# Eight PSUM banks split five to three between attention scores and everything else, with a new order of the operations

**Trace summary.** The page is one execution under the profiler, slowest core; times in us unless marked ns, Lnnn a source line. Parts: engine busy times, 40 slices in busy tenths (PEclk is TensorE's granted clock), DMA queues, the critical chain, the costliest instruction groups (busy, mean ns, idle before and its releaser), DMA issues.

```text
span 1330.6 us, 29798 instructions
## 1 busy us (share of the span) xinstructions
PE 1137.1 (85%) x10369; PEld 760.9 (57%) x10369; DVE 871.4 (65%) x1970; ACT 602.2 (45%) x1700; POOL 365.1 (27%) x289
## 2 busy tenths in 40 slices
PE   3668999988957999988977699998896689999888
PEld 2335666765623676566543366766564346676655
DVE  6774668765477466886456747777746656687764
ACT  2523655553342356555235255555523426554541
POOL 2342353200034434320002462240002334423000
PEclk9777999999986799999997799989997869998999
DMA  8500000001200000000110000000021000000001
GB/s 130 116 0 9 1 2 2 2 2 37 69 1 8 1 2 2 2 1 2 56 50 1 8 2 1 2 2 1 10 64 34 1 8 2 2 2 1 2 21 60
DMA packets 45307, 24.02 MB, mean 18 GB/s; under 512 B 20704, under 2 KB 43560, under 8 KB 45136
## 3 DMA queue, kind: packets, MB, share of 16 engines
q1 hardware_dynamic: 40880, 20.31, 6.5%
q10 hardware_dynamic: 4272, 1.70, 0.5%
HBM read 20.93 MB, written 1.40 MB: 17 GB/s over the span
## 4 chain that ended last, share of the span: by engine, by line
PE 59%; issue 20%; DVE 18%; POOL 2%; ACT 1%; DVEq 1%; DMA 0%; SPq 0%; POOLq 0%; ACTq 0%
PE bank L1204 48%; PE bank L1251 8%; DVE arena L898 2%; DVE probT L703 2%; DVE rk L824 1%; PE bank L1312 1%; DVE nmax L771 1%; DVE rk L825 1%; POOL og L555 1%; POOL og L553 1%; DVE kmask L881 1%; DVE qs L587 1%; DVE rs L619 0%; PE bank L1306 0%; DVE rs L618 0%
## 5 line engine op out<-in xcount | busy, mean ns | idle before, releaser
L1086 ACT ACTIVATE prob<-bank,nmax 128x128 f32<-128x128 f32 (+3 forms) x512 | 263.4, 529 | 115.7 <-DVE nmax L771 67.3
L1204 PE MATMUL bank<-arena 32*128 32x384 f32 (+3 forms) x3328 | 273.1, 467 | 39.8 <-DVE arena L898 32.6
L771 DVE TENSOR_REDUCE nmax<-bank 128x1 f32<-128x128 f32 (+2 forms) x384 | 171.9, 505 | 110.1 <-PE bank L1204 108.1
L1204 PEld LDWEIGHTS bank<-arena 32*128 32x128 f32 x3328 | 156.5, 196 | 134.9 <-issue 54.7
L1251 PE MATMUL bank<-cst,prob 128*128 128x128 f32 x1280 | 179.2, 281 | 23.8 <-ACT prob L1086 19.0
L1042 ACT ACTIVATE probT<-bank 128x512 f32<-128x512 f32 x176 | 101.8, 599 | 171.4 <-PE bank L1251 171.4
L1251 PEld LDWEIGHTS bank<-cst,prob 128*128 128x128 f32 x1280 | 145.2, 143 | 55.1 <-ACT prob L1086 40.5
L553 POOL TENSOR_TENSOR og<-og 128x512 f32<-128x512 f32 x16 | 20.3, 1266 | 440.6 <-DVE og L729 266.0
L1204 PE MATMUL bank<-xnT,wexp 128*128 128x512 f32 x256 | 115.6, 594 | 0.5
L703 DVE COPY probT<-bank 128x512 f32<-128x512 f32 x144 | 95.8, 684 | 17.7 <-PE bank L1251 17.7
L1204 PE MATMUL bank<-probT,arena 128*32 128x128 f32 x2560 | 92.2, 288 | 16.6 <-DVE probT L703 16.6
(11 more groups left out here) (267 smaller groups left out, 1754.9 us busy)
## 6 DMA issues: line engine op xcount, KB each, us to landing
wexp<-L_ffn_kernel_gating_EDF SPq DMA_DIRECT2D x32, 128.0 KB, 2.2
wexp<-L_ffn_kernel_up_EDF SPq DMA_DIRECT2D x32, 128.0 KB, 2.2
wexp<-L_ffn_kernel_down_EFD SPq DMA_DIRECT2D x32, 128.0 KB, 2.1
bias<-ext_dram SPq DMA_DIRECT2D x8, 256.0 KB, 10.8
xs<-x_next ACTq DMA_DIRECT2D x4, 256.0 KB, 2.7
out<-x SPq DMA_DIRECT2D x4, 256.0 KB, 3.5
wwink<-L_attn_w_wink SPq DMA_DIRECT2D x3, 256.0 KB, 4.8
wselk<-L_attn_w_selk SPq DMA_DIRECT2D x3, 256.0 KB, 4.7
```

What stands on the lines that cost most here:

```text
L771: ins = dve.tensor_reduce(nmax[:, r, k:k + 1], bank[r][:, c0:c0 + w], AX_X, ALU.max, negate=True)
L1086: ins = act.activation(prob[:, r, c0:c0 + w], bank[r][:, c0:c0 + w], ACT.Exp, bias=nmax[:, r, k:k + 1], accum_out=sums[:, g % 2, a, q, r:r ...
L1204: return pe.matmul(out, l, r, start=start, stop=stop, skip_group_check=True)
```

**Starting point.**

| | before |
|---|---|
| median of 3 runs | 1333.3 us (1332.45 to 1333.51) |
| the profiled execution's own time | 1332.37 us |
| its span in the profile | 1330.6 us |
| mean granted TensorE clock | 0.919 of full speed |
| TensorE matmul busy | 1137.1 us, 85% |
| VectorE busy | 871.4 us, 65% |
| ScalarE busy | 602.2 us, 45% |
| GpSimd busy | 365.1 us, 27% |

**Computes.**

```python
x  = x + L0_attn(layernorm(x)) + L0_ffn(layernorm(x))       # first layer, quantized FFN
xn = layernorm(x)
nq, ckv = rms(xn @ w_cq) * g_qnorm, rms(xn @ w_ckv) * g_kvnorm
q  = concat(nq @ w_dq_nope, rope(nq @ w_dq_rope))           # 16 heads, 32 + 64
k1 = concat(ckv @ w_dk_nope, rope(xn @ w_krope) / 16);  v1 = ckv @ w_dv
sel = xn at the 32 tokens with the largest xn @ w_imp
ks = concat of sel @ w_selk with its rope part turned;  vs = sel @ w_selv
kw = concat of xn @ w_wink with its rope part turned;   vw = xn @ w_winv
a1 = softmax(causal(q k1^T / sqrt(96))) v1
a2 = softmax(q ks^T / sqrt(96)) vs                          # 32 selected keys, no mask
a3 = softmax(causal(q kw^T / sqrt(96))) vw
x  = x + (g0*a1 + g1*a2 + g2*a3) @ w_proj + moe(xn)         # 8 experts, top 2
```

**Modification.** The scores go round through five banks: the n-th score block of the batch uses bank n mod 5. All other results go round through the three remaining banks. The scores of a window now wait for the first three exponentials of the window before, and no longer for all four. The maxima have two sets of columns, taken in turn by window. ORDER and END have other orders; the operations in them are the same, but which of VectorE and ScalarE makes a copy out of PSUM changes for some. In a group VectorE now makes 13 of the 20 transposed copies and ScalarE 7 (before 9 and 11), all five cPV are on VectorE, and cQA, cQB, cKA, cKN1, cV1 and cAV2 are on ScalarE, cKN3 on VectorE.

```diff
--- before.py
+++ after.py
@@ -55,6 +55,8 @@
 NW = len(WINDOWS)
 NH = NW * GH
 N_, A_, B_ = 0, 1, 2
+SCORES = 5
+RING1 = 8 - SCORES
 
 
 E = 8
@@ -87,13 +89,26 @@
 
 
 ORDER = {
-    "pe": ["S PV- REP1 AV2- T0 T1 REP0", "S T3- T2- QA KA KB T1 PV- T2 T0", "S PROJ T3- KN1 QB KN3 PV- T1 T2",
-           "S T3- T0- S2 T0 PV- T1", "S V3 T2- T3- V1 PV- QN TP2 T1 T0 T2 T3"],
-    "dve": ["rec M0 M1 M2 cPV- M3 mREP1 cAV2- C1 C0 mREP0", "M0 M1 cQA M2 C2- M3 cKA cKB", "M0 M1 C3- M2 cPROJ M3",
-            "cKN1 cQB M0 M1 M2 M3 C0- S2max S2sum", "M0 M1 C3- C2- M2 M3 cV1 cPV- cQN cTP2 C1 C3"],
-    "act": ["cf E0 E1 E2 E3", "C3- E0 E1 E2 E3 C0 cPV- C2 C1", "E0 E1 E2 E3 C2 cPV- cKN3 C1",
-            "C3- E0 E1 E2 E3 S2exp C0 cPV- C1", "cV3 E0 E1 E2 E3 C2 C0"],
-    "pool": ["", "mix", "ropeK", "ropeQ", ""],
+    "pe": ["S T3- T0- AV2- PV- REP1 T0 REP0 T1",
+           "S KA T3- T2- KB PV- T0 QA T1",
+           "S T2- T3- PROJ PV- KN3 QB T0 T1",
+           "S T2- T3- S2 PV- T1",
+           "S KN1 T0- T2- V3 T3- QN PV- TP2 V1 T2 T1"],
+    "dve": ["rec M0 C0- M1 M2 cPV- mREP1 M3 C1 mREP0",
+            "M0 M1 M2 C3- cKB cPV- M3 C0 C1",
+            "M0 C3- M1 cPROJ M2 cPV- cKN3 C0 M3",
+            "M0 M1 M2 C3- S2max M3 cPV-",
+            "S2sum M0 M1 C0- C2- C3- M2 cQN cPV- cTP2 M3 C1 C2"],
+    "act": ["cf C3- E0 cAV2- E1 E2 C0 E3 cKA",
+            "E0 C2- E1 E2 E3",
+            "cQA C2- E0 E1 E2 cQB E3 C1",
+            "C2- E0 E1 E2 S2exp E3 C1 cKN1",
+            "E0 cV3 E1 E2 E3 cV1"],
+    "pool": ["",
+             "mix",
+             "ropeK",
+             "ropeQ",
+             ""],
 }
 
 EXTRA = {
@@ -110,9 +125,9 @@
     "pool": "ropeK ropeR",
 }
 END = {
-    "pe": "PV- REP1 REP0 AV2- PROJ XQ",
-    "dve": "rec mREP1 mREP0 cAV2- cPROJ",
-    "act": "cf cPV- cXQ",
+    "pe": "T0- T3- AV2- PV- REP0 REP1 PROJ XQ",
+    "dve": "rec C3- cAV2- cPV- mREP0 mREP1 cPROJ",
+    "act": "cf C0- cXQ",
     "pool": "mix",
 }
 BY_WINDOW = "S PV cPV".split() + [k + str(r) for k in "METC" for r in range(GH)]
@@ -329,7 +344,7 @@
         c2 = sb("c2", [P, 16])
         og2 = sb("og2", [P, S])
         square = og2[:, :].rearrange("p (t n) -> p t n", t=TT)
-        nmax = sb("nmax", [P, 4, 2])
+        nmax = sb("nmax", [P, 2 * GH, 2])
         prob = sb("prob", [P, GH, 512])
         probT = sb("probT", [P, GH, 512])
         sums = sb("sums", [P, 2, 2, TT, GH])
@@ -371,7 +386,7 @@
         STARTED = """exp_done ring_act x1_part dn_ready""".split()
 
         def use(key):
-            return bank[4 + USES.index(key) % 4]
+            return bank[SCORES + USES.index(key) % RING1]
 
         def filled(key, b, also=None):
             n = max(USES.index(k) for k in (key, also) if k)
@@ -395,6 +410,9 @@
 
         def exps(b, g, u):
             return s["exp_done"], FIRST + b * NG * NH + GH * (g * NW + u)
+
+        def score_bank(g, u, r):
+            return bank[(GH * (g * NW + u) + r) % SCORES]
 
         def before(g, u):
             n = g * NW + u - 1
@@ -765,10 +783,10 @@
                 n = b * NG * NH + GH * (g * NW + u) + r
                 dve.wait_ge(s["s_ready"], n + 1)
                 if len(WINDOWS[u]) == 2 and WINDOWS[u][0][3] == WINDOWS[u][1][3]:
-                    ins = dve.tensor_reduce(nmax[:, r, :], bank[r][:, :].rearrange("p (k n) -> p k n", k=2), AX_X, ALU.max, negate=True)
+                    ins = dve.tensor_reduce(nmax[:, (g * NW + u) % 2 * GH + r, :], score_bank(g, u, r)[:, :].rearrange("p (k n) -> p k n", k=2), AX_X, ALU.max, negate=True)
                 else:
                     for k, (_, _, c0, w) in enumerate(WINDOWS[u]):
-                        ins = dve.tensor_reduce(nmax[:, r, k:k + 1], bank[r][:, c0:c0 + w], AX_X, ALU.max, negate=True)
+                        ins = dve.tensor_reduce(nmax[:, (g * NW + u) % 2 * GH + r, k:k + 1], score_bank(g, u, r)[:, c0:c0 + w], AX_X, ALU.max, negate=True)
                 ins.then_inc(s["max_ready"], 1)
 
             def turn_first_queries(b, st):
@@ -995,13 +1013,14 @@
 
 
                 last = OPS["dve"]["end"]
-                assert [k[0] for k in last] == ["rec", "mREP1", "mREP0", "cAV2", "cPROJ"], last
+                assert [k[0] for k in last] == ["rec", "C3", "cAV2", "cPV", "mREP0", "mREP1", "cPROJ"], last
                 weights(NG - 1, b)
+                copies(last[1], b, st, None)
                 fuses(0, 0)
-                for key in last[1:4]:
+                for key in last[2:6]:
                     copies(key, b, st, None)
                 fuses(1, 1)
-                copies(last[4], b, st, None)
+                copies(last[6], b, st, None)
                 dve.wait_ge(*read(("PROJ", NG - 1), b))
                 add_expert(0, 0)
                 with dve.Fori(1, E // 2) as e2:
@@ -1083,8 +1102,8 @@
                 if (g, u) != (0, 0):
                     act.wait_ge(*filled((f"T{r}",) + before(g, u), b))
                 for k, (a, q, c0, w) in enumerate(WINDOWS[u]):
-                    ins = act.activation(prob[:, r, c0:c0 + w], bank[r][:, c0:c0 + w], ACT.Exp,
-                                         bias=nmax[:, r, k:k + 1], accum_out=sums[:, g % 2, a, q, r:r + 1])
+                    ins = act.activation(prob[:, r, c0:c0 + w], score_bank(g, u, r)[:, c0:c0 + w], ACT.Exp,
+                                         bias=nmax[:, (g * NW + u) % 2 * GH + r, k:k + 1], accum_out=sums[:, g % 2, a, q, r:r + 1])
                 ins.then_inc(s["exp_done"], 1)
 
             def weights(g, b):
@@ -1187,10 +1206,10 @@
                         act.activation(esg[:, f, :], bank[f][:, :], ACT.Silu).then_inc(s["esg_done"], 1)
 
                 last = OPS["act"]["end"]
-                assert [k[0] for k in last] == ["cf", "cPV", "cXQ"], last
+                assert [k[0] for k in last] == ["cf", "C0", "cXQ"], last
                 weights(NG - 1, b)
+                copies(last[1], b)
                 silu(0)
-                copies(last[1], b)
                 silu(1)
                 copies(last[2], b)
                 with act.Fori(2, E) as e:
@@ -1232,7 +1251,7 @@
                 ps = use(key)
                 n = USES.index(key)
 
-                after = USES[n - 4:n - 3] if n >= 4 else []
+                after = USES[n - RING1:n - RING1 + 1] if n >= RING1 else []
                 if kind == "PV":
                     after = after + [(f"T{r}", g, key[2]) for r in range(GH)] + [("V3" if key[2] < 2 else "V1", g)]
                 elif kind == "AV2":
@@ -1322,7 +1341,8 @@
 
             def scores(g, u, b):
 
-                pe.wait_ge(*exps(b, g, u))
+                n = FIRST + b * NG * NH + GH * (g * NW + u)
+                pe.wait_ge(s["exp_done"], n if g == u == 0 else n - 1)
                 if u == 0:
                     if g == 0:
                         pe.wait_ge(s["q_turned"], b + 1)
@@ -1340,10 +1360,10 @@
                         for r in range(GH):
                             rows = slice(32 * r, 32 * r + 32)
                             keys = (k1 if a == 0 else kw)(g, x)
-                            mm(bank[r][:, c0:c0 + w], q1(g, x)[rows, q * P:(q + 1) * P], keys[rows, 0:w], x == N_ and c0 == 0, False)
+                            mm(score_bank(g, u, r)[:, c0:c0 + w], q1(g, x)[rows, q * P:(q + 1) * P], keys[rows, 0:w], x == N_ and c0 == 0, False)
                 tiles = [(c0 + w) // P - 1 for _, _, c0, w in WINDOWS[u]]
                 for r in range(GH):
-                    out = b4[r][:, tiles[0]:tiles[-1] + 1:max(tiles[-1] - tiles[0], 1), :]
+                    out = b4[(GH * (g * NW + u) + r) % SCORES][:, tiles[0]:tiles[-1] + 1:max(tiles[-1] - tiles[0], 1), :]
                     mm(out, ident_b[:, :], bc(mask_b[:, :].rearrange("p (a n) -> p a n", a=1), [P, len(tiles), P]), False, True).then_inc(s["s_ready"], 1)
 
             pe.wait_ge(s["xq_ready"], 1)
@@ -1484,11 +1504,13 @@
 
 
                 last = OPS["pe"]["end"]
+                for key in last[:2]:
+                    fills(key, b)
                 gate_up(0, 0)
-                for key in last[:4]:
+                for key in last[2:6]:
                     fills(key, b)
                 gate_up(1, 1)
-                for key in last[4:]:
+                for key in last[6:]:
                     fills(key, b)
                 for w in reads(last, b):
                     pe.wait_ge(*w)
```

**Forecast.** The prediction took TensorE to set the pace in the second group and sought the gain in the third and last: 2.4 + 1.0 - 0.8 = 2.6 us a batch, 10.4 us over four batches, so 1323 us, between 1303 and 1345.

**Effect.** New time over old: 1.0068, so slower.

The kernel after takes 1340.8 us (1337.1 to 1348.0, six runs) against 1332.9 us (1330.8 to 1333.5, six runs) of before: a ratio of 1.0068, with a 95% interval of 1.0042 to 1.0094. The profiled execution of after took 1340.69 us.

What follows compares the result with a forecast made beforehand.

Steps and rivals of the forecast that it cites:

- All three terms of the prediction's sum: Per batch: 2.4 us won in the third group, 1.0 us in the last, 0.8 us lost to the three-bank ring.
- The 2.4 us for the third group: Third group: half of its 4.84 us excess returns, as GpSimd starts ahead and meets fewer router comparisons; 2.4 us a batch.
- The 1.0 us for the fourth group: Last group, 3.4 us wait for an exponential: fifth score bank starts the next scores one exponential earlier; 1.0 us a batch.
- The 0.8 us for the short ring: Three banks let TensorE run only two fills ahead of the copies: one more 0.82 us wait, 0.8 us a batch.
- TensorE sets the pace in the second group: Second group: TensorE is busy 45.78 of 46.48 us, so the change cannot win more than 0.7 us there.
- The score banks bind nothing today: Other side: none of the 3.4 us returns; one 0.82 us wait in each of 16 groups, 13 us, 1346 us; slower 0.33.

**Why the prediction was wrong.**

The prediction said 1323 us, faster; the kernel took 1340.8 us, slower by 0.68% (0.42 to 0.94%). The main cause is two stretches at the two ends of the attention that became longer, 24.1 us over four batches, against 16.3 us that the four groups between them won. From the transposes of the normed latents to the first scores a batch takes 2.2 us more (77.0 to 85.8 us over four batches): with three banks one projection can only be made behind the wait for the turned queries. The last window of the last group takes 3.8 us more (28.8 to 44.1 us over four): VectorE has more copies there ahead of the last maximum, and TensorE waits twice and runs the rest of the window at a lower granted clock, 0.74 instead of 1.00. With both places put right, one name moved at the start of a batch and another order in the one last window, the kernel took 1331.9 us, 0.9999 of before (0.9989 to 1.0009): nothing of the slowdown was left, and no gain either. All three terms of the prediction's sum failed. The 2.4 us for the third group came, as far as they came, with a higher clock and not from GpSimd's earlier start. The 1.0 us for the fourth group hung on a wait that no score bank shortens, and the group lost. The 0.8 us for the short ring was 2.2 us, at another place.

- *TensorE sets the pace in the second group, so at most 0.7 us can be won there.* Right: 46.48 us became 45.83, with TensorE busy 45.49 of them.
- *Half of the third group's excess, 2.4 us a batch, comes back, because GpSimd starts ahead of the router's comparisons.* The size came near by luck, 1.5 us (204.1 to 198.2 us over four batches); the mechanism gave nothing. The comparisons fell from 7.1 to 5.5 us, but VectorE's next two steps, which now met GpSimd, rose from 0.6 to 3.0 and from 0.4 to 1.4 us. What the group won was the clock: a mean granted clock of 1.00 instead of 0.93. With only the start of the batch put right the group took 204.5 us over four batches again, although its order was the new one and the comparisons took as long as after the change. The Trainium skill, page "SBUF — State Buffer", section "Who interferes with whom", says that a VectorE instruction with two SBUF inputs contends with a GpSimd instruction that reads SBUF; the trace agrees, with 1.29 us for a comparison beside GpSimd and 0.21 us without.
- *In the last group TensorE waits 3.4 us for an exponential; the fifth score bank gives 1.0 us of it back.* This step failed, in sign and in what it took the wait for. The wait was that of a transpose for the exponential of its own window, whose scores had long been finished, so no score bank could shorten it. The new order put another in its place, 2.82 us for a copied transpose. Up to its last scores the group still won 1.9 us a batch (144.7 to 137.3 us over four), mostly by the clock (see below), but its last window lost 3.8. There the projections of a next group, which give TensorE work in the other groups, are missing. Already before TensorE waited 2.47 us there for a copy of VectorE; the new order has VectorE make three copies in a row in place of two, and the maximum of the fourth head behind two more. The wait became 2.91 us, a second one of 1.21 us came, and from the value product on the same 53 matmuls took 4.98 us instead of 3.25, at a clock of 0.74 instead of 1.00. With two of those copies on ScalarE and that maximum ahead, the window fell from 11.02 to 8.64 us, at a clock of 1.00, with waits of about 1 us. A part of the 8.64 - 7.21 us that stays is moved work: the window now holds one transposed block more.
- *Three banks in place of four cost one more wait of 0.82 us a batch.* Mis-sized, and sought at the wrong place. The 0.82 us was a mean of five waits, and one of the five was the 2.47 us of the last window. Within the groups no cost of the short ring was seen: with the new order on four score banks, four or three ring banks gave 1417.8 and 1418.9 us; with five score banks that can't be compared, as there are eight banks in all. It cost 2.2 us a batch where the prediction did not look, ahead of the first scores. There the key projection KN1 came three places behind QA, whose bank is free only when VectorE has turned the first queries, behind the whole token selection. TensorE stood 4.91 us instead of 2.92 and then had one projection more to make ahead of the scores, which themselves ran slower, 5.08 against 4.25 us, at a lower clock. With the query projection QN made ahead of QA and QB the stretch was back at 18.9 us.
- *The score banks bind nothing today* (the other side's argument, 1346 us). Right for the order before, where TensorE waited 2.5 us in all for exponentials ahead of the scores, and wrong for the new order: on four score banks it waited 83.7 us in 72 waits, and the kernel took 1417.8 us. Without the fifth score bank, and with the three ring banks kept, it took 1418.9 us. So the new order needs that bank; what the bank would do for the old order no run shows. Together they win about 0.6 us a batch in the second group.
- *What no term held: the granted clock.* Of the 16.3 us that the groups won, 13.3 are in the third and fourth group up to its last scores. When the two waits were put right, those two stretches took 12.7 us more again (198.2 + 137.3 to 204.5 + 143.7 us), in windows with nearly the same work and a clock of 0.86 and 0.84 instead of 1.00. What the new order and the banks won in the four groups was then 3.8 us over all four batches (746.9 to 743.1 us), where the prediction had 2.4 + 1.0 us a batch, 13.6. So too an edit that took 2.6 us a batch off the start alone left the kernel at 1345.8 us (1343.8 to 1347.5), no faster than the 1340.8 us (1337.1 to 1348.0) without it.

What stays open is why the clock falls at those places and not at others. It is not the order of the instructions alone, nor the time since the batch began alone: with only the last window reordered, the same window of one kernel took 9.14 us at a clock of 1.00 in the second batch and 12.00 us at 0.72 in the third. It began 178.1 and 178.3 us behind the transposes of the latents, and in the 37.07 us ahead of it TensorE was busy 34.33 and 34.34 us at a clock of 1.00. The Trainium skill, page "TensorE: Matmul & The Clock Gate", section "Part 1: The HAM clock gate", says that the check on TensorE's activity runs freely and does not begin anew with the kernel. These rows would fit such a check, but no run here shows it.

**What to carry to other kernels.**

A ring with fewer places is to be walked through at the stage's ends as well as in its steady part: for each result, look up whose bank it takes now and when that bank's reader runs. Before a wait is credited to a change, look up what was waiting and for what: a transpose that waits for its own exponential gains nothing from one more bank for scores. An order that is balanced for groups with filler work between is to be read again for the last group, where the filler is missing. A saving of a few microseconds ahead of stretches that now and then run at the lower clock is only a saving once the granted clock of the later windows has been looked at.

**What the runs showed of the hardware.**

The clock of TensorE can give back what an earlier stretch won: 2.6 us a batch saved at the start came with 1.7 and 1.5 us more in two windows whose work was the same, at a mean granted clock of 0.86 and 0.84 in place of 1.00, partly 1.2 GHz instead of 2.4. The clock of a window is not settled by what stands in it and ahead of it in the lists: the same window of one kernel took 9.14 us (1.00) in one batch and 12.00 us (0.72) in the next, behind 37 us in which TensorE had been busy alike. Products of 64 elements a row on VectorE took 0.22 us on the mean without GpSimd beside them and 0.80 us with it, so the new order, which moved GpSimd's work and the router's steps by a microsecond or two against each other, moved the slow instructions from one router step to the next: the four kinds of steps took 9.9 us together, before 8.1.
